# Two interleaved LSTMs on one core: B's high part moved ahead of A's low part, A's matmuls moved ahead of B's

### What is the reference?

```python
def step(carry, xt):
    h, c = carry
    gates = xt + h @ Whh.T
    i, f, g, o = jnp.split(gates, 4)
    c = jax.nn.sigmoid(f) * c + jax.nn.sigmoid(i) * jnp.tanh(g)
    h = jax.nn.sigmoid(o) * jnp.tanh(c)
    return ((h, c), h)
...
z = lstm_unbatched(h, Wih_e, Whh_e, bih_e, bhh_e)     # 10 units
out = lstm_unbatched(z, Wih_d, Whh_d, bih_d, bhh_d)   # 256 units
```

### Which lines change?

TensorE's order: A's product with A's high part comes first, B's second. The low part of A is waited for and multiplied before the encoder's input instead of after it; B's product with A's low part moves from behind A's last matmul to the place just ahead of the wait for B's low part, and so ahead of A's last three matmuls. The output gates read B's half of the state first. VectorE's order: B's high part is made ahead of A's low part, and at both high parts the two waits change places. The new constant is used nowhere.

```diff
@@ -48,6 +48,7 @@
 XE_LO = list(range(98, P)) + list(range(20, 30))
 C_ONE = 80.0
 SATURATE = 60.0
+APART = 8
 
 
 VECS = ['L0_gnn_b_gcn', 'L1_gnn_b1', 'L1_gnn_b2', 'L1_gnn_bn1_gamma', 'L1_gnn_bn1_beta', 'L1_gnn_bn1_mean',
@@ -684,28 +685,28 @@
 
                     O = (3,)
                     pe.wait_ge(a_hi, t + u + 1)
+                    by_hi(a, 0, 0)
                     by_hi(b, 1, 0)
-                    by_hi(a, 0, 0)
                     pe.wait_ge(b_hi, t + u + 1)
                     by_hi(a, 0, 1)
+                    pe.wait_ge(a_lo, t + u + 1)
+                    by_lo(a, 0, 0)
                     pe.wait_ge(z_ready, t + u + 1)
                     for gate in range(3):
                         pe.matmul(a[:, ZAT + gate * BL + s:ZAT + gate * BL + s + 1], w_in[:, 3 * gate + 2, :], z_in[:, u:u + 1],
                                   start=False, stop=False, skip_group_check=True)
                     pe.matmul(oa[:, ZAT + s:ZAT + s + 1], w_in[:, 11, :], z_in[:, u:u + 1],
                               start=False, stop=False, skip_group_check=True)
-                    pe.wait_ge(a_lo, t + u + 1)
-                    by_lo(a, 0, 0)
+                    by_lo(b, 1, 0)
                     pe.wait_ge(b_lo, t + u + 1)
                     by_lo(a, 0, 1).then_inc(a_ready, 1)
                     by_lo(b, 1, 1)
-                    by_lo(b, 1, 0)
                     by_hi(b, 1, 1).then_inc(b_ready, 1)
-                    for k in range(KF):
+                    for k in (1, 0):
                         by_hi(oa, 0, k, O)
                         last = by_lo(oa, 0, k, O)
                     last.then_inc(oa_ready, 1)
-                    for k in range(KF):
+                    for k in (1, 0):
                         by_hi(ob, 1, k, O)
                         last = by_lo(ob, 1, k, O)
                     last.then_inc(ob_ready, 1)
@@ -791,19 +792,19 @@
                     scale_o(AZ, acted_oa).then_inc(oa_scaled, 1)
                     dve.wait_ge(b_terms, n)
                     cell_of(acted_b, terms_b).then_inc(b_cell, 1)
+                    dve.wait_ge(a_tanh_c, n)
                     dve.wait_ge(oa_scaled, n)
-                    dve.wait_ge(a_tanh_c, n)
                     state(h_hi[:, even, 0:1], a).then_inc(a_hi, 1)
                     dve.wait_ge(ob_acted, n)
                     scale_o(BB, acted_ob).then_inc(ob_scaled, 1)
 
                     dve.scalar_tensor_tensor(out=z_hi[:], in0=tanh_c[:, u, z:z + 1], scalar=o_scaled[:, u, z:z + 1],
                                              in1=z_low[:], op0=ALU.mult, op1=ALU.mult).then_inc(z_split, 1)
+                    dve.wait_ge(b_tanh_c, n)
+                    dve.wait_ge(ob_scaled, n)
+                    state(h_hi[:, even, 1:2], b).then_inc(b_hi, 1)
                     dve.wait_ge(a_hi, n + 1)
                     state_lo(h_lo[:, even, 0:1], a, h_hi[:, even, 0:1]).then_inc(a_lo, 1)
-                    dve.wait_ge(ob_scaled, n)
-                    dve.wait_ge(b_tanh_c, n)
-                    state(h_hi[:, even, 1:2], b).then_inc(b_hi, 1)
                     dve.wait_ge(z_split, n)
                     state_lo(z_column, z, z_hi[:]).then_inc(z_ready, 1)
                     dve.wait_ge(b_hi, n + 1)
```

### What did one profiled run look like?

The page is one execution under the profiler, slowest core; times in us unless marked ns, Lnnn a source line. Parts: engine busy times, 40 slices in busy tenths (PEclk is TensorE's granted clock), DMA queues, the critical chain, the costliest instruction groups (busy, mean ns, idle before and its releaser), DMA issues. The chain is left out here.

```text
span 3571.3 us, 122686 instructions
## 1 busy us (share of the span) xinstructions
PE 2845.4 (80%) x44164; PEld 2032.0 (57%) x44164; DVE 2064.7 (58%) x10857; ACT 1154.8 (32%) x5313; POOL 999.1 (28%) x1406
## 2 busy tenths in 40 slices
PE   8798677777777777777576697469997978997985
PEld 6555577777777777777433333245554644554653
DVE  4476666666666666666554544225654554654562
ACT  0133344444444444444222233101114631112651
POOL 0265000000000000000073000017863527882530
PEclk9899555555555555555598655786777986876997
DMA  0233000000000000000052000003321223331210
GB/s 11 85 103 91 1 0 0 0 0 0 0 0 0 0 0 0 0 0 0 18 161 80 18 0 12 23 28 88 91 77 37 61 62 90 92 91 29 60 42 8
DMA packets 121110, 130.09 MB, mean 36 GB/s; under 512 B 74403, under 2 KB 93015, under 8 KB 120551
## 3 DMA queue, kind: packets, MB, share of 16 engines
q0 software_dynamic: 87040, 87.83, 9.2%
q1 hardware_dynamic: 31714, 37.24, 3.5%
q10 hardware_dynamic: 2306, 4.41, 0.3%
HBM read 124.83 MB, written 3.84 MB: 36 GB/s over the span
## 5 line engine op out<-in xcount | busy, mean ns | idle before, releaser
L673 PE MATMUL lstm_ps_b<-lstm_h_hi,lstm_w_rec 128*128 128x1 f16 x7584 | 390.5, 167 | 285.8 <-DVE lstm_h_hi L774 285.8
L673 PEld LDWEIGHTS lstm_ps_b<-lstm_h_hi,lstm_w_rec 128*128 128x128 f16 x7584 | 300.2, 105 | 337.7 <-DVE lstm_h_hi L774 337.7
L819 POOL TENSOR_TENSOR l_h_all<-lstm_o_scaled,lstm_tanh_c 128x2 f32 x632 | 124.5, 197 | 1276.7 <-DVE lstm_h_hi L774 1276.7
L763 DVE SCALAR_TENSOR_TENSOR lstm_terms_a<-lstm_acted_a 128x4 f32<-128x4 f32 x632 | 103.3, 164 | 403.4 <-ACT lstm_acted_a L725 403.4
L673 PE MATMUL lstm_ps_a<-lstm_h_hi,lstm_w_rec 128*128 128x1 f16 x7584 | 334.4, 167 | 0.0
L725 ACT ACTIVATE lstm_acted_a<-lstm_ps_a 128x6 f32<-128x6 f32 x632 | 111.2, 176 | 653.6 <-PE lstm_ps_a L681 653.6
L673 PEld LDWEIGHTS lstm_ps_a<-lstm_h_hi,lstm_w_rec 128*128 128x128 f16 x7584 | 295.9, 105 | 0.0
L1698 POOL DMA_INDIRECT mess_rows<-table,mess_index x170 | 215.6, 1268 | 249.2 <-DVE mess_index L1786 233.8
L778 DVE SCALAR_TENSOR_TENSOR lstm_h_lo<-lstm_tanh_c,lstm_o_scaled,lstm_h_hi 128x1 f16<-128x1 f32 x1264 | 274.5, 217 | 0.0
L1409 POOL DMA_INDIRECT scores_left<-table,scores_index x170 | 210.8, 1240 | 190.6 <-DVE scores_index L1497 151.0
L1411 POOL DMA_INDIRECT scores_right<-table_r,scores_index x170 | 209.7, 1234 | 51.8 <-issue 37.8
(11 more groups left out here) (375 smaller groups left out, 8151.8 us busy)
## 6 DMA issues: line engine op xcount, KB each, us to landing
gin_attr<-edge_attr SPq DMA_DIRECT2D x85, 125.0 KB
sums_dst_row<-dst_row SPq DMA_DIRECT2D x17, 312.5 KB, 3.5
sums_prev_row<-prev_row SPq DMA_DIRECT2D x17, 312.5 KB, 4.4
scores_attr<-small_attr_t SPq DMA_DIRECT2D x170, 15.6 KB, 2.6
scores_left<-table,scores_index POOLq DMA_INDIRECT x170, 4.2
scores_right<-table_r,scores_index POOLq DMA_INDIRECT x170, 3.9
mess_rows<-table,mess_index POOLq DMA_INDIRECT x170, 4.1
sums_rows<-x_table,sums_index POOLq DMA_INDIRECT x85
```

The lines of the kernel that those rows point to most:

```text
L673: ins = pe.matmul(out[:, at:at + 1], w_rec[:, k, part, m:m + P], h_hi[:, before, k:k + 1], start=False, stop=False, skip_group_check=True)
L763: return dve.scalar_tensor_tensor(out=terms[:], in0=acted[:, 0:2, :], scalar=1.0, in1=acted[:, 2:4, :], op0=ALU.add, op1=ALU.mult)
L819: pool.tensor_tensor(mem.h_all[:, :, bass.ds(t + u, 1)].rearrange("p k one -> p (k one)"), o_scaled[:, u, 0:3:2], tanh_c[:, u, 0:3:2], ALU ...
```

### What were the times without the change?

| what | value |
|---|---|
| median of three runs | 3565.4 us |
| profiled execution, its own time / its span | 3573.11 / 3571.3 us |
| busy share of the span: TensorE matmul, VectorE, ScalarE | 80%, 58%, 32% |
| granted TensorE clock, 1000 to 1020 us (inside the loop) | 0.50 |
| one step inside the loop, first matmul to first matmul, 999.94 to 1002.08 us | 2.14 us |
| last idle time of TensorE in that step, ended by VectorE's high part of A | 0.52 us |

### What did the forecast say?

The prediction took a ring of engines through A's high part and output gate to bound the loop's 632 steps of 2.14 us; saving 0.04 to 0.06 us each, 25 to 38 us, took 3565 us to 3534, range 3512 to 3560.

### Faster or slower?

The edit cost 0.67% of the run time.

The changed kernel takes 3583.11 us (median of six runs, 3582.09 to 3595.82) against 3562.68 us for the kernel before on the same chip (six runs, 3557.63 to 3572.44). The ratio, taken over all the runs and not from the two medians, is 1.0067, 95% interval 1.0045 to 1.009: slower by about 24 us (the medians differ by 20). The forecast was 3534 us, faster.

What follows compares the result with a forecast made beforehand.

Steps and rivals of the forecast that it cites:

- Where the gap came from: On TensorE in the loop: the second six loads wait for B's high part, a gap of 0.06 to 0.07 us.
- about 0.07 later, but ... read only behind 18 matmuls, so it should not stall: A's low part, made behind B's high part, comes about 0.07 us later without stalling TensorE, being read behind 18 matmuls.
- the sum: Per loop step: gap of 0.06 to 0.07 us closes, A's gates 0.01 later, waits may cost 0.02; net 0.04 to 0.06.
- may take back 0.02: At the high parts: the exchanged waits, the tanh's now ahead as its own instruction, may cost 0.02 us a step.
- about 0.07 us to spare: In the kernel before, the branch through A's first three gates had about 0.07 us of slack before A's high part.
- The way to a slower kernel: B's high part late, gap stays, A's gates 0.08 us later, waits 0.02: 0.03 us a step, about 3584 us; slower 0.09.
- the forecast gain: In the loop: net 0.04 to 0.06 us a step, over 632 steps 25 to 38 us.

### Why was the prediction wrong?

The kernel got slower by 0.67% where it was forecast about 0.9% faster. The main cause is two costs per step, 0.07 and 0.05 us, against a gain of 0.06 to 0.07. B's high part came sooner and closed a gap of that length on TensorE, but a few matmuls later TensorE waited 0.02 us for A's low part and 0.05 for the encoder's input, so the output gate of A ended no earlier: the gain was gone. Behind it, from the end of A's scaled output gate to A's high part, which starts the next step, it took 0.10 us instead of 0.05, for of the two exchanged waits the dearer one now lay on that gate: this is the loss. Two runs show the two parts. With the encoder's four matmuls moved behind three others, so that they no longer wait, and nothing else altered, the kernel took 3557.49 us, ratio to the kernel before 0.9986, where the change had 1.0067. With VectorE's old order put back alone, the gap was where it had been and the later waits were gone, but the 0.10 us stayed, and the kernel was as slow as with the change: 3593.34 us, ratio 1.0087.

- **Where the gap came from: right.** It was said that six matmuls of A waited for B's high part, 0.06 to 0.07 us, since A's low part was made ahead of it. After the change they wait 0.01 us. With VectorE's old order put back alone the gap was there again, and the ratio was 1.0087, not the 1.018 that giving up a real gain of 0.07 us a step would have cost.
- **A's low part, "about 0.07 later, but ... read only behind 18 matmuls, so it should not stall": this step failed.** It came 0.18 us later, 0.45 behind A's high part instead of 0.27, and TensorE stalled on it by 0.02 us; on the encoder's input, of which the sum said nothing, it stalled by 0.05. I had taken VectorE's three instructions behind the scaled gate of B as changing places at no cost, so that the encoder's input would keep its time. The encoder's input starts 0.59 us behind A's high part, not 0.47. Of these 0.12 us, 0.06 lie ahead of B's high part (0.19 us behind the instruction in front of it, 1002.16 to 1002.35, where in the kernel before the next instruction followed that one by 0.13), and 0.05 behind it (A's low part follows it by 0.12, where the encoder's input had followed by 0.07).
- **The exchanged waits "may take back 0.02": this step failed too.** The prediction took the tanh's wait, now written first, for the one that becomes an instruction of its own. In these traces an instruction carries at most one wait, and the wait written last stands alone ahead of it, here that for the scaled gate. From the end of what the lone wait waits for to the start of the high part it is 0.10 us; for the other it is 0.05 us or less, 0.03 in the steps where that operand came last. So the two orders differ by 0.05 us or more, with a sign that depends on which operand arrives last. With A's old order alone the kernel took 3610.64 us (ratio 1.0147): the tanh, by then as late as the scaled gate, had the dear wait. With B's old order alone it took 3566.55 us (ratio 1.0026): there the exchange had put the dear wait on the operand that mattered and delayed the encoder's input.
- **A's first three gates have "about 0.07 us to spare": wrong as a reading of the page before.** There the tanh ended at 1001.76 and A's high part started at 1001.86, and 0.07 of that 0.10 us was read as slack. It was the dear wait's own latency: 0.10 is what the tanh needed again in the runs where it had that wait (1004.34 to 1004.44, and 1003.64 to 1003.74). The tanh had nothing to spare, and the scaled gate, 0.05 ahead, at most 0.02. So no slack was there to absorb that the tanh ended 0.09 us later in the step (1.91 us behind its first matmul instead of 1.82), where the sum had the gates 0.01 later.
- **The way to a slower kernel: its time right by luck, its mechanism not.** It gave 3584 us, by the gap staying, three more matmuls ahead of A's gates and 0.02 us for the waits. The gap did not stay, and the matmuls were not the loss by themselves: with B's product back in its old place alone, so that 28 matmuls stand ahead of A's gates again, the kernel took 3594.65 us, ratio 1.0099, and gained nothing. Only with A's waits put back as well did it fall, to 3569.49 us (ratio 1.0025): from the scaled gate's end to A's high part it was 0.05 us again. One branch cannot win while the other holds A's high part, so the 0.10 us there is the work of both, the three matmuls and the exchanged waits.

What stays open: why the lone wait is the dearer one, and what the order of the two halves in the output gates does, which was not put back alone; TensorE has no wait inside those gates in the timelines of either kernel. The register instruction named below was not moved, so its share is read from the traces and was not tried. No run has the gap closed without later waits and A's high part 0.05 us behind the scaled gate as well, so the forecast gain itself was never seen.

### What carries over to other kernels?

Closing one gap on an engine that works through a row of waits gains nothing until the next wait has room: list for each later wait when its data ends and when the engine will arrive there, with every producer's new time, before adding up the gap. A wait that turns out short of room can be filled with work that is ready, which here won back the whole loss. Where an instruction has two waits, find out in the trace which of them stands alone (here the one written last), give the other to the operand that arrives last, and read 0.10 us from an operand's end to the consumer's start as the price of the lone wait, not as slack.

### What did the runs show of the hardware?

The price of the second wait was new to me. In the trace the wait that stands alone is a record of 21 ns, and the semaphore that it names changes with the order in which the waits are written. In the changed kernel it starts some 39 ns behind the end of the scaled gate, and the high part 65 ns behind its start, 0.10 us together. What the other wait costs shows in one step of eight, where the scaled gate (1010.68) ends well ahead and the tanh (1010.77) last; there A's high part follows 0.03 to 0.04 us behind the tanh:

```profile
1010.52 0.16 DVE L772 TENSOR_SCALAR lstm_o_scaled<-lstm_acted_oa 128x2 f32<-128x2 f32 x1
1010.57 0.20 ACT L734 ACTIVATE lstm_tanh_c<-lstm_acted_a 128x2 f32<-128x2 f32 x1
...
1010.81 0.16 DVE L775 TENSOR_TENSOR lstm_h_hi<-lstm_o_scaled,lstm_tanh_c 128x1 f16<-128x1 f32 x1
```

The page "VectorE: DVE Perf Modes" of the Trainium skill, section "The DRAIN you can't avoid", found that chained copies took as long with a semaphore after each as with one at the end: "the semaphore costs nothing extra here". No run here chains copies in that way. A second wait on one instruction was not free in this case: behind an operand with the lone wait the high part started 0.10 us later, behind one with the other wait 0.03 to 0.04 us. The page "Perfetto Trace Analysis" of the Trainium skill, section "DVE / Act Engine Instruction", puts decoding and the push to the wait queue ahead of an instruction's wait for its semaphores; that fits the cheap wait, 0.03 to 0.04 us, which by that order an instruction sits out already decoded; that the dear one, 0.10 us, pays for decoding is argued, not shown.

A register instruction of 40 ns, which the trace gives the line of the wait for A's high part, stands on VectorE between B's high part and A's low part in six steps of eight. In the kernel before it was hidden: A's low part started 0.13 us behind the instruction in front of it in every step. In the changed kernel A's low part starts 0.12 us behind B's high part in those six steps (1002.35 to 1002.47 above), and 0.08 in the other two, as these lines of its timeline show, and the steps that these two open are two of the three shorter ones:

```profile
1015.53 0.16 DVE L775 TENSOR_TENSOR lstm_h_hi<-lstm_o_scaled,lstm_tanh_c 128x1 f16<-128x1 f32 x1
...
1015.61 0.22 DVE L779 SCALAR_TENSOR_TENSOR lstm_h_lo<-lstm_tanh_c,lstm_o_scaled,lstm_h_hi 128x1 f16<-128x1 f32 x1
```
